# Gating the up product in place in PSUM, with the small matmuls gathered in one bank

### What is the reference?

```python
h = _layernorm(x) * (1 + cb) + sb                      # x: (8, 512, 128)
x = x + gb * _L0_ffn_ref(h, ...)

def _L0_ffn_ref(hidden_states, classifier_weight, e_score_correction_bias, gate_up_proj, down_proj):
    # 32 routed and 8 zero experts, inner width 64, 6 chosen of 40
    logits = x @ classifier_weight.T
    scores = jax.nn.softmax(logits, axis=-1)
    _, topk_idx = jax.lax.top_k(scores + e_score_correction_bias[None, :], K)
    topk_w = jnp.take_along_axis(scores, topk_idx, axis=1) * SCALE
    w_full = jnp.zeros((T, E_T), jnp.float32).at[jnp.arange(T)[:, None], topk_idx].add(topk_w)
    out0 = x * w_full[:, E_R:].sum(axis=-1, keepdims=True)
    routed_w = w_full[:, :E_R].T
    def body(out, xs):
        Wgu, Wd, we = xs
        gate, up = jnp.split(x @ Wgu.T, 2, axis=-1)
        y = jax.nn.silu(gate) * up @ Wd.T
        return (out + we[:, None] * y, None)
    out, _ = jax.lax.scan(body, out0, (gate_up_proj[:E_R], down_proj, routed_w))
```

### Which lines change?

`take_up` writes its product into the PSUM bank that holds the up product, and `weigh` reads it there. There are four up banks (2 to 5), reused when the weighting of the pair four before is done. The SBUF buffers of the gated product are gone. y, the z transposes, the logits, the transposed weights and the final transposes all use bank 7, with waits between them, and several of these small steps move by one or two pairs.

```diff
--- before.py
+++ after.py
@@ -65,8 +65,7 @@
         bank = ctx.enter_context(nc.psum_tensor("bank", [P, 8, 512], F32))
         SCAN = (0, 1)
         SIDE = (2, 3, 4, 5, 6, 7)
-        GATE_B, UP_B = (0, 1), (2, 3)
-        Y_B, FT_B = 4, 5
+        GATE_B, UP_B = (0, 1), (2, 3, 4, 5)
         DOWN_B = 6
         PREP_B = 7
         MISC = (6, 7)
@@ -163,15 +162,12 @@
         GROUP = 4
         LEAD = 2
         LAG = 3 + LEAD
-        gated_own = sb("gated_own", [P, 2, 512])
         route_own = sb("route_own", [P, GROUP, 512])
         route_w = (x_all[:, 4:8, :, :].rearrange("p b j d -> p b (j d)"),
                    rows_room[:, 0:GROUP * 512].rearrange("p (k n) -> p k n", k=GROUP),
                    scan_in[:, :, :].rearrange("p w (k n) -> p (w k) n", n=512),
                    route_own[:, :, :])
         zero_rep = rows_room[:, GROUP * 512:(GROUP + 1) * 512]
-        gated = (gated_own[:, 0, :], gated_own[:, 1, :], rows_room[:, (GROUP + 1) * 512:(GROUP + 2) * 512],
-                 raw_u[:, 1536:2048])
         weight_t = wmod_sb[0:E_R + 1, 0:512]
         now_mod = sb("now_mod", [P, 2])
         now_gb = sb("now_gb", [P, 2])
@@ -335,7 +331,7 @@
         ROW_ORDER = [(R_CA1, CA1, 0), (R_SA, SA, 0), (R_CA1, CA1, 1), (R_SA, SA, 1), (R_GA, GA, 0), (R_GA, GA, 1)]
         SWEEP_STEPS = SWEEPS * SEG_LEN
         N_IN_SCAN = SWEEP_STEPS - 1
-        LATE_BANK = (3, 7, 5, 6, 2)
+        LATE_BANK = (3, 4, 5, 6, 2)
         assert len(SIDE_WORK) - N_IN_SCAN == len(LATE_BANK)
 
         def rows_to(k):
@@ -501,9 +497,9 @@
                                         ALU.subtract).then_inc(lo_done, 1)
                     if has_next and p == 2:
                         prepare_lo(c + 1, 1 - par)
-                    if has_two and p == 4:
+                    if has_two and p == 5:
                         prepare_x1(c + 2)
-                    if has_two and p == 8:
+                    if has_two and p == 9:
                         prepare_rstd(c + 2)
 
             pool.wait_ge(res_done, B)
@@ -643,7 +639,7 @@
             def prepare_weights(n):
                 act.wait_ge(weight_mm, n + 1)
                 wait(act, weight_kept, n * 16)
-                a.activation(weight_t, bank[0:E_R + 1, FT_B, :], ACT.Identity).then_inc(weight_t_done, 1)
+                a.activation(weight_t, bank[0:E_R + 1, PREP_B, :], ACT.Identity).then_inc(weight_t_done, 1)
 
             def high_part(q, slot):
                 wait(act, down_mm, q - 3)
@@ -666,7 +662,7 @@
                         prepare_exp(c + 1)
                     if has_next and p == 11:
                         prepare_weights(c + 1)
-                    if has_two and p == 13:
+                    if has_two and p == 14:
                         prepare_z(c + 2)
 
             prepare_h2(0, 0)
@@ -828,7 +824,7 @@
 
             def make_v(n):
 
-                return v.tensor_tensor(v_t[:, :, :].rearrange("p j d -> p (j d)"), bank[:, Y_B, :], xn_all[:, n, :], ALU.mult)
+                return v.tensor_tensor(v_t[:, :, :].rearrange("p j d -> p (j d)"), bank[:, PREP_B, :], xn_all[:, n, :], ALU.mult)
 
             def first_in(to):
 
@@ -995,14 +991,14 @@
             def finish(c):
                 dve.wait_ge(ft_mm, c + 1)
                 wait(dve, out_dma, 16 * c)
-                v.tensor_tensor(out_sb[:, :, :].rearrange("p j d -> p (j d)"), bank[:, FT_B, :],
+                v.tensor_tensor(out_sb[:, :, :].rearrange("p j d -> p (j d)"), bank[:, PREP_B, :],
                                 h_all[:, c, :, :].rearrange("p j d -> p (j d)"), ALU.add).then_inc(out_ready, 1)
 
             def take_up(q, p):
 
                 dve.wait_ge(silu_done, q + 1)
                 dve.wait_ge(up_mm, q + 1)
-                v.tensor_tensor(gated[p % 4], silu_g[:, p % 2, :], bank[:, UP_B[p % 2], :], ALU.mult).then_inc(gated_done, 1)
+                v.tensor_tensor(bank[:, UP_B[p % 4], :], silu_g[:, p % 2, :], bank[:, UP_B[p % 4], :], ALU.mult).then_inc(gated_done, 1)
 
             def weigh(q, p, c):
 
@@ -1010,7 +1006,7 @@
                 if p % GROUP == 0:
                     dve.wait_ge(in_route[p // GROUP], (c + 1) * 32)
                 wait(dve, lo_done, q - 3)
-                v.tensor_tensor(act4[:, p % 4, :], gated[p % 4], route_w[p // GROUP][:, p % GROUP, :], ALU.mult).then_inc(act_done, 1)
+                v.tensor_tensor(act4[:, p % 4, :], bank[:, UP_B[p % 4], :], route_w[p // GROUP][:, p % GROUP, :], ALU.mult).then_inc(act_done, 1)
 
             def experts(c, par, has_prev, has_next, has_two):
                 for p in range(PAIRS):
@@ -1030,18 +1026,18 @@
                         prepare_scores(c + 1)
                     if has_next and p == 8:
                         prepare_mark(c + 1)
-                    if has_prev and p == 9:
-                        finish(c - 1)
                     if has_next and p == 9:
                         prepare_weights(c + 1)
-                    if has_two and p == 10:
+                    if has_prev and p == 10:
+                        finish(c - 1)
+                    if has_two and p == 11:
                         prepare_stats(c + 2)
                     if has_prev or p != LEAD:
                         take_up(q, p)
                     if has_next and p == 4:
                         at[0] = 0
                         prepare_shift(c + 1)
-                    if has_two and p == 5:
+                    if has_two and p == 6:
                         prepare_v(c + 2)
                     if has_next and p == 7:
                         prepare_top(c + 1)
@@ -1177,7 +1173,7 @@
             def make_y(n, g):
 
                 for j in range(NT):
-                    done = mm(bank[:, Y_B, j * P:(j + 1) * P], H[:, g * T + j * P:g * T + (j + 1) * P], c_batch[:, n, :], start=True, stop=True)
+                    done = mm(bank[:, PREP_B, j * P:(j + 1) * P], H[:, g * T + j * P:g * T + (j + 1) * P], c_batch[:, n, :], start=True, stop=True)
                 return done
 
             def seed(dst, cols, last):
@@ -1247,26 +1243,38 @@
 
             def prepare_y(n, g):
                 pe.wait_ge(v_done, n)
+                if not isinstance(n, int) or n > 1:
+                    pe.wait_ge(shifted_done, n)
                 make_y(n, g).then_inc(y_mm, 1)
 
             def prepare_zt(n):
                 pe.wait_ge(z_done, n + 1)
-                wait(pe, shifted_done, n)
+                if not isinstance(n, int) or n > 1:
+                    pe.wait_ge(weight_t_done, n)
+                else:
+                    wait(pe, shifted_done, n)
                 for j in range(NT):
                     done = nc.tensor.transpose(bank[:, PREP_B, j * P:(j + 1) * P], z[:, j, :], ident[:, 0:P])
                 done.then_inc(zt_mm, 1)
 
             def prepare_logits(n, par):
                 pe.wait_ge(h2t_done, n + 1)
+                if isinstance(n, int) and n == 1:
+                    pe.wait_ge(weight_t_done, 1)
                 for j in range(NT):
                     done = mm(bank[:, PREP_B, j * E_T:(j + 1) * E_T], h2t[par][:, j * P:(j + 1) * P], cls_t[:, :], start=True, stop=True)
                 done.then_inc(logit_mm, 1)
 
             def prepare_weights(n):
                 pe.wait_ge(weight_done, n + 1)
-                wait(pe, out_ready, n - 1)
-                for j in range(NT):
-                    done = mm(bank[0:E_R + 1, FT_B, j * P:(j + 1) * P], weight[:, j, 0:E_R + 1], ident[:, 0:P], start=True, stop=True)
+                if isinstance(n, int) and n == 0:
+                    pe.wait_ge(h2t_done, 2)
+                elif isinstance(n, int) and n == 1:
+                    pe.wait_ge(v_done, 3)
+                else:
+                    pe.wait_ge(out_ready, n - 1)
+                for j in range(NT):
+                    done = mm(bank[0:E_R + 1, PREP_B, j * P:(j + 1) * P], weight[:, j, 0:E_R + 1], ident[:, 0:P], start=True, stop=True)
                 done.then_inc(weight_mm, 1)
 
             def split_product(dst, which, pair, hi, lo, first=True, last=True):
@@ -1283,11 +1291,13 @@
                 split_product(bank[:, DOWN_B, :], 2, p, act_hi[:, p % 4, :], act_lo[:, p % 4, :],
                               p == 0, p == PAIRS - 1).then_inc(down_mm, 1)
 
-            def transpose_down(c, weights):
+            def transpose_down(c, weights, values):
                 pe.wait_ge(f_done, c + 1)
                 pe.wait_ge(weight_t_done, weights)
-                for j in range(NT):
-                    done = nc.tensor.transpose(bank[:, FT_B, j * P:(j + 1) * P], f_t[:, j * P:(j + 1) * P], ident[:, 0:P])
+                pe.wait_ge(v_done, values)
+                pe.wait_ge(shifted_done, weights)
+                for j in range(NT):
+                    done = nc.tensor.transpose(bank[:, PREP_B, j * P:(j + 1) * P], f_t[:, j * P:(j + 1) * P], ident[:, 0:P])
                 done.then_inc(ft_mm, 1)
 
             def gate_product(c, par, p):
@@ -1300,8 +1310,8 @@
                     if p == 0:
```

(16 more changed lines are left out.)

### What did one profiled run look like?

How to read it: one execution, slowest core, us unless ns; L and a number is a source line. 1 busy time by engine, 2 the same in 40 slices (tenths; PEclk the granted TensorE clock), 3 DMA queues, 4 the chain that set the end, 5 groups by cost and what they waited for, 6 DMA issues and landing times. The chain is left out here.

```text
span 471.0 us, 6783 instructions
## 1 busy us (share of the span) xinstructions
PE 397.7 (84%) x1817; PEld 302.1 (64%) x1817; DVE 363.6 (77%) x791; ACT 249.9 (53%) x464; POOL 266.0 (56%) x271
## 2 busy tenths in 40 slices
PE   8376389998496997999695979997998799889994
PEld 5332277665374886788474867885886587568782
DVE  4998856356179888988983989789888878788884
ACT  4797135346073755575462555753655465555451
POOL 4687940022085964675572657755875576457663
PEclk9789769999879999999998889998999899999999
DMA  8870000000691592098039401980493089039500
GB/s 214 147 133 0 1 0 1 1 0 1 153 212 21 134 210 44 29 206 175 0 96 211 105 0 50 194 162 22 105 216 65 28 195 186 0 92 215 103 24 22
DMA packets 33738, 44.45 MB, mean 94 GB/s; under 512 B 2397, under 2 KB 15904, under 8 KB 33704
## 3 DMA queue, kind: packets, MB, share of 16 engines
q1 hardware_dynamic: 33688, 44.07, 44.8%
q10 hardware_dynamic: 16, 0.00, 0.0%
HBM read 41.43 MB, written 2.64 MB: 94 GB/s over the span
## 5 line engine op out<-in xcount | busy, mean ns | idle before, releaser
L500 POOL TENSOR_TENSOR act_lo<-gu_raw,act_hi 128x512 fp32r<-128x512 f32 x127 | 181.5, 1437 | 137.9 <-ACT act_hi L651 137.3
L651 ACT ACTIVATE act_hi<-gu_raw 128x512 fp32r<-128x512 f32 x128 | 80.7, 631 | 103.8 <-DVE gu_raw L1013 86.0
L1273 PE MATMUL bank<-h_hi,w_hi 128*128 128x512 f32 x256 | 109.6, 428 | 29.1 <-DVE gu_raw L1005 14.5
L658 ACT ACTIVATE gu_raw<-bank 128x512 f32<-128x512 f32 x128 | 75.6, 591 | 55.2 <-PE bank L1275 54.8
L1274 PE MATMUL bank<-h_lo,w_hi 128*128 128x512 f32 x256 | 104.0, 406 | 0.0
L1275 PE MATMUL bank<-h_hi,w_lo 128*128 128x512 f32 x256 | 103.7, 405 | 0.0
L1273 PEld LDWEIGHTS bank<-h_hi,w_hi 128*128 128x128 f32 x256 | 49.9, 195 | 48.5 <-DVE gu_raw L1005 17.6
L1275 PEld LDWEIGHTS bank<-h_hi,w_lo 128*128 128x128 f32 x256 | 49.8, 195 | 12.2
L1274 PEld LDWEIGHTS bank<-h_lo,w_hi 128*128 128x128 f32 x256 | 50.3, 196 | 9.4
L1273 PE MATMUL bank<-act_hi,w_hi 128*128 128x512 f32 x128 | 52.6, 411 | 2.4 <-POOL act_lo L500 1.7
L1005 DVE TENSOR_TENSOR gated_own<-gu_raw,bank 128x512 f32<-128x512 f32 x64 | 43.6, 682 | 13.3 <-PE bank L1275 8.9
(11 more groups left out here) (174 smaller groups left out, 685.0 us busy)
## 6 DMA issues: line engine op xcount, KB each, us to landing
x_all<-kept_w SPq DMA_DIRECT2D x16, 512.0 KB, 6.6
rows_room<-kept_w SPq DMA_DIRECT2D x16, 512.0 KB, 10.7
scan_in<-kept_w SPq DMA_DIRECT2D x16, 512.0 KB, 14.2
route_own<-kept_w SPq DMA_DIRECT2D x16, 512.0 KB, 13.3
x_all<-in_L_attn_x_dram SPq DMA_DIRECT2D x4, 512.0 KB, 7.1
gu_raw<-_L_ffn_gate_up_proj_dram SPq DMA_DIRECT2D x4, 512.0 KB, 9.7
rows_room<-kept_w SPq DMA_DIRECT2D x8, 256.0 KB, 8.2
out_dram<-dn_raw SPq DMA_DIRECT2D x8, 256.0 KB, 2.3
```

Source lines behind the costliest of these rows:

```text
L500: g.tensor_tensor(act_lo[:, p % 4, :], act4[:, p % 4, :], act_hi[:, p % 4, :].bitcast(F32), ALU.subtract).then_inc(lo_done, 1)
L651: a.activation(act_hi[:, slot, :], act4[:, slot, :], ACT.Identity).then_inc(hi_done, 1)
L658: a.activation(silu_g[:, p % 2, :], bank[:, GATE_B[p % 2], :], ACT.Silu).then_inc(silu_done, 1)
L1273: mm(dst, w_hi[:, which, pair, :], hi, start=first, stop=False)
```

### How long did it take before?

| | |
|---|---|
| measured time | 473.56 us (472.33 to 474.59) |
| profiled execution | 472.79 us, span 471.0 us, mean granted TensorE clock 0.941 |
| TensorE busy | 397.7 us, 84% of the span |
| VectorE busy | 363.6 us, 77% |
| GpSimd busy | 266.0 us, 56% |
| ScalarE busy | 249.9 us, 53% |
| DMA | 44.45 MB, mean 94 GB/s |

### What was predicted before the run?

Of a 42.6 us batch TensorE's share is 37.3; 5.3 are lost mid-batch, where the chain runs through VectorE. Gains of 2.8 and 0.3 less 0.2 give 2.9 a batch, about 21 us: 473.6 to 452.6; predicted 453, range 439 to 468.

### Faster or slower?

Run time went down by 3.7%.

The changed kernel takes 456.71 us (median of 4 runs, 453.96 to 456.81), the kernel before 473.25 us beside it. The ratio is 0.9634, with a 95% interval of 0.9591 to 0.9678: 3.7% faster, 16.5 us less.

What follows compares the result with a forecast made beforehand.

Steps and rivals of the forecast that it cites:

- the main cause: VectorE's weighting multiply, slow with two SBUF operands, takes 0.68 to 0.72 us with the gated product in PSUM.
- the crowded part: Mid-batch, where the next batch's routing joins VectorE's two passes per pair: about seven pairs save 0.4 us each, 2.8 us.
- The earlier release of the up banks: Four up banks release TensorE at the weighting four pairs back, one gating multiply (0.68 us) earlier: perhaps 0.3 us a batch.
- The waits at the shared bank: New waits of the shared bank, each on work VectorE has mostly done one or two pairs before: cost 0.2 us a batch.
- The way to the other side: TensorE waits 0.8 us at three shared-bank places, PSUM write cancels the weighting's saving: batch grows 1 us, 481 us; slower 0.06.

### Why was the prediction right, and which terms were not?

**The direction and the main cause were right.** The prediction said that VectorE's weighting multiply is slow because of its two SBUF operands, and that with the gated product in PSUM it takes 0.68 to 0.72 us. It took 0.675 to 0.684. With the gated product alone put back into SBUF, in the same four-bank layout, the kernel took 472.09 us and the changed one 456.71: the place of that operand is the main cause, 3.19 of the 3.66 points.

**The mechanism behind it is GpSimd.** The prediction blamed the two SBUF operands and named no reason why they should be slow. Two pairs of rows, from the kernel before and from the changed kernel, have GpSimd's subtraction start 0.04 us ahead of the weighting:

```profile
295.87 1.29 POOL L500 TENSOR_TENSOR act_lo<-gu_raw,act_hi 128x512 fp32r<-128x512 f32 x1 [0.50 <-ACT act_hi L651]
295.91 1.80 DVE L1013 TENSOR_TENSOR gu_raw<-gated_own,route_own 128x512 f32<-128x512 f32 x1
```

```profile
296.34 1.30 POOL L496 TENSOR_TENSOR act_lo<-gu_raw,act_hi 128x512 fp32r<-128x512 f32 x1 [1.04 <-PE bank L1283]
296.38 0.69 DVE L1009 TENSOR_TENSOR gu_raw<-bank,x_all 128x512 f32<-128x512 f32 x1
```

With two SBUF operands the multiply ends 0.55 us after GpSimd does (297.71 against 297.16), as if it had stood still until then; with one it runs through beside it. All 57 multiplies over 0.9 us in the kernel before end 0.54 to 0.56 us after such a GpSimd instruction. Where the multiply started first (28 times), it took 0.68 us, and GpSimd's subtraction took 1.48 to 1.83 us in place of its usual 1.3. With GpSimd's instruction cut to an eighth of its columns in the kernel before, the multiply fell to 0.69 to 0.77 us with both operands in SBUF. The Trainium skill, SBUF — State Buffer, "Who interferes with whom", has this rule: a VectorE instruction with two SBUF inputs contends with a GpSimd instruction that reads SBUF, and one with at most one SBUF input outside the two-port modes does not. The traces agree with both halves.

**The size of the gain in the crowded part was a little high.** The prediction took 0.4 us for each of seven pairs, 2.8 us a batch. Between the kernel with the gated product in SBUF and the changed one lie 15.4 us, 2.1 us for each of 7.5 batches; two batches that ran at full clock in both are 2.1 and 2.5 us shorter. Part of what VectorE's shorter work gave was lost again to TensorE's clock, as the next paragraph tells.

**The earlier release of the up banks was mis-sized.** It was put at 0.3 us a batch. With the old, later release added to the changed kernel the time was 452.53 us, 4.2 us less and not more. Batches at full clock took the same 40.4 to 40.5 us either way, so the release is worth nothing in them, and 0.9 us in one batch. What differs is the granted clock of TensorE, which the prediction left out: in the profiled execution of the changed kernel it fell in three more batches, and each of them was 1.55 to 1.59 us longer than with the later release, 4.7 us in all. Why the clock falls behind some waits and not behind others is open.

**The waits at the shared bank were mis-sized most.** The step "each on work that VectorE has mostly done one or two pairs before: 0.2 us" failed at one place. The routing weights' transposes stand at pair 11 and wait for the final sum of the batch before, which VectorE does at pair 10, after its whole softmax and top 6, when it is latest: 1.74 us in each batch. The weights themselves were copied 1.3 us before the transposes began (319.04 against 320.37 us), and TensorE was ready at 318.63, so by an estimate from these rows about 0.4 us of this wait would be there with a bank of their own. In the kernel before, the same transposes waited as long, 1.8 us at full clock, but for the weights; the faster VectorE and the later pair had nearly removed that wait, and the shared bank put another in its place. With the transposes at pair 12 the wait was gone and the kernel took 446.27 us, 10.4 us less, of which near 6 us are shorter batches (39.3 against 40.5 us) and 4.7 us the three falls of the clock, which did not occur there either. It stood on TensorE's in-order path.

The sum came out near (452.6 against 456.7 us) and the range of 439 to 468 held it. Its three terms, 2.8 and 0.3 us a batch for and 0.2 against, were all on the hopeful side, and the range was wide enough for that. The way to the other side that the prediction feared did not come: of the three places named at the shared bank (the logits' subtraction, the value product, the final sum) TensorE waited at the last alone, and writing the gating multiply into PSUM cost 10 ns (692 against 682) where the weighting saved 0.4 us.

### What carries over to other kernels?

When a VectorE operation of one shape has durations from 0.68 to 1.80 us in a trace, look at what GpSimd does at the slow ones; keeping one of two SBUF operands in PSUM made the duration steady here, 0.65 to 0.69 us in all 128 multiplies. When small steps are gathered in one bank, look at which of them waits for the engine at the moment when that engine is latest, and put it one pair later. Look at TensorE's granted clock behind a wait before you price it: behind a wait of 1.7 us that was the last of its batch, the clock fell in three of six batches and each fall cost 1.6 us more. And ask what comes behind a fall: in the kernel before, where another wait followed, a fall cost nothing: the batches took 42.6 us with it and without.

### What did the runs show of the hardware that was not expected?

- **One wait more made the kernel faster.** With the later release of the up banks put back beside the new one, the kernel took 452.53 us in place of 456.71. Behind waits of 1.74 us (changed kernel) and 2.53 us (before) the granted clock was in some batches 0.61 and 0.59 over the 4 us that hold the slow matmuls (321 to 325 and 323 to 327 us), which followed each other at 0.43 us in place of 0.23; those are the levels of 1.2 and 2.4 GHz. Not every such wait did it: in the changed kernel the clock fell behind three of six waits of 1.73 to 1.79 us, and with the gated product back in SBUF behind one of six. With one wait more, TensorE waited 0.5, 0.8 and 0.55 us in place of 0.5 and 1.74, and behind none of these waits did the clock fall; it fell in one batch alone, near 250 us, where every kernel has a wait of 3.9 to 5.9 us. That it is the cutting up of the wait which keeps the clock up was not tested by itself. The Trainium skill, TensorE: Matmul & The Clock Gate, "What's actually happening", describes a clock gate that knows just these two rates; the pace in the rows agrees. Over the whole span the changed kernel had a clock of 0.936 in three runs and 0.943 in the fourth, which was also the fastest (453.96 against 456.63 us or more); with the later release it was 0.947 to 0.950.
- **PSUM is not dearer than SBUF for this shape.** Without a GpSimd instruction beside it the weighting takes 677 ns on average with an operand in PSUM (15 times in the changed kernel), and 676 ns with both in SBUF (19 times in the kernel before). Writing in place into PSUM costs 10 ns (692 against 682). The Trainium skill, Perfetto Trace Analysis, "Optimizing Scalar/DVE Operations", gives VectorE an overhead of about 60 ns on SBUF and 125 ns on PSUM; those 65 ns do not appear here.
- **A small copy became slower, and GpSimd is what holds it up.** The copy of four columns that ends the routing (L975, now L971) took 0.51 us on average before and 1.12 us after in the stage, though its operands did not change. In both kernels it ends 0.02 to 0.03 us after GpSimd's subtraction; it is longer now because it starts earlier beside it (0.23 us after the subtraction's start at 317.72, where in the kernel before it was 0.83). With that subtraction cut to an eighth of its columns, in the kernel before, no GpSimd instruction ran beside the copy in these six batches, and it took 0.16 to 0.17 us. One weighting multiply stands between it and the final sum that TensorE waits for, so that by an estimate from these rows (1.08 less 0.17) it carries 0.9 us of VectorE's lateness there. The changed kernel, and then the kernel with the short subtraction:

```profile
317.72 1.29 POOL L496 TENSOR_TENSOR act_lo<-gu_raw,act_hi 128x512 fp32r<-128x512 f32 x1 [1.59 <-ACT act_hi L647]
317.95 1.08 DVE L971 COPY weight<-zero_w 128x4 f32<-128x4 f32 x1
```

```profile
309.75 0.17 DVE L976 COPY weight<-zero_w 128x4 f32<-128x4 f32 x1
```
